# Transposes gathered in groups of eight instead of four, and drains replaced by semaphore waits, in a selective-scan and quantised-matmul kernel

**Profile.** How to read it: one execution, slowest core, us unless ns; L and a number is a source line. 1 busy time by engine, 2 the same in 40 slices (tenths; PEclk the granted TensorE clock), 3 DMA queues, 4 the chain that set the end, 5 groups by cost and what they waited for, 6 DMA issues and landing times.

```text
span 7647.2 us, 27791 instructions; the slowest of 8 cores (7615.2 to 7647.2 us)
## 1 busy us (share of the span) xinstructions
PE 1479.4 (19%) x5594; PEld 530.7 (7%) x5664; DVE 3725.5 (49%) x4392; ACT 1520.3 (20%) x1258; POOL 0.2 (0%) x4
## 2 busy tenths in 40 slices
PE   1000001010003410000002222222222216501551
PEld 0000000000000000000000000000000012201220
DVE  1222222222211113999987888888888740024002
ACT  0000000000000133566542222222222110001000
POOL 0000000000000000000000000000000000000000
PEclk9999999999999555555555555555555558755775
DMA  2455544554455543000012000000000132332333
GB/s 53 64 62 74 66 63 69 66 66 72 63 74 111 164 160 108 20 17 17 17 30 41 17 17 17 17 17 17 17 17 17 40 116 74 99 128 97 94 99 113
DMA packets 450792, 474.71 MB, mean 62 GB/s; under 512 B 263936, under 2 KB 349952, under 8 KB 446240
## 3 DMA queue, kind: packets, MB, share of 16 engines
q1 hardware_dynamic: 450624, 472.93, 28.0%
HBM read 330.10 MB, written 142.75 MB: 62 GB/s over the span
## 4 chain that ended last, share of the span: by engine, by line
issue 27%; DMA 22%; DVE 21%; PE 12%; SPq 10%; ACT 8%; DVEq 1%; ACTq 0%
PE ps_big L914 6%; SPq L221 5%; ACT slab L650 3%; DMA slab<-wq_st 3%; DVE slab L672 3%; DMA fc<-W 3%; DMA fd<-x_all 3%; DMA fa<-x_all 2%; PE ps_tr L271 2%; SPq L291 2%; DMA f16a<-f_st 2%; DMA gd_st<-slab 2%; DVE st L231 2%; DMA slab<-xT_st 2%; ACT wsrep L247 2%
## 5 line engine op out<-in xcount | busy, mean ns | idle before, releaser
L680 DVE TENSOR_TENSOR_SCAN slab<-slab,carry 128x1024 bf16<-128x1024 bf16 x512 | 1174.2, 2335 | 0.0
L650 ACT ACTIVATE slab<-slab,A_sb 128x1024 bf16<-128x1024 bf16 x512 | 556.3, 1139 | 1518.5 <-DMA slab<-gd_st 1185.8
L726 PE MATMUL py<-slab,ident_sb 128*128 128x512 bf16 x1003 | 490.3, 615 | 1290.2 <-DVE slab L689 1289.3
L587 ACT ACTIVATE slab<-fc,bias,A_sb 128x1024 bf16<-128x1024 f32 x512 | 583.0, 1227 | 438.3 <-DVE bias L561 438.3
L618 DVE SCALAR_TENSOR_TENSOR slab<-slab 128x1024 bf16<-128x1024 bf16 x512 | 604.7, 1217 | 6.6 <-ACT slab L587 6.6
L914 PE MATMUL ps_big<-slab 128*128 128x512 bf16 x2006 | 476.8, 400 | 326.5 <-DMA slab<-wq_st 323.9
L672 DVE TENSOR_TENSOR slab<-slab 128x1024 bf16<-128x1024 bf16 x512 | 339.7, 684 | 239.7 <-DMA slab<-gd_st 239.7
L271 PE MATMUL ps_tr<-ident_sb,slab 128*128 128x128 bf16 x1024 | 149.6, 300 | 1398.6 <-DVE slab L264 1246.6
L929 DVE TENSOR_TENSOR fc<-ps_big,wsrep 128x512 f32<-128x512 f32 x64 | 39.7, 682 | 767.2 <-PE ps_big L914 767.2
L689 DVE TENSOR_TENSOR slab<-slab 128x1024 bf16<-128x1024 bf16 x512 | 334.9, 674 | 0.0
L247 ACT ACTIVATE wsrep<-fb,st 128x4096 f32<-128x4096 f32 x16 | 59.3, 3707 | 1384.8 <-DVE st L241 1384.8
(11 more groups left out here) (89 smaller groups left out, 1504.9 us busy)
## 6 DMA issues: line engine op xcount, KB each, us to landing
slab<-wq_st SPq DMA_DIRECT2D x64, 1024.0 KB, 10.8
slab<-xT_st SPq DMA_DIRECT2D x96, 512.0 KB, 3.8
fb<-W SPq DMA_DIRECT2D x128, 256.0 KB, 7.5
wq_st<-slab SPq DMA_DIRECT2D x32, 1024.0 KB, 16.2
fc<-W SPq DMA_DIRECT2D x128, 256.0 KB, 19.1
fa<-x_all SPq DMA_DIRECT2D x32, 512.0 KB, 21.7
xT_st<-slab SPq DMA_DIRECT2D x16, 1024.0 KB, 7.8
fd<-x_all SPq DMA_DIRECT2D x32, 512.0 KB, 22.5
```

Source lines behind the costliest of these rows:

```text
L587: sfin(s.activation(slab[:, qb + k * P : qb + (k + 1) * P], fc[:, 0:P], AF.Exp, scale=A_sb[:, dt * N + n : dt * N + n + 1], bias=bias16[:, ...
L650: sfin(s.activation(slab[:, qb + k * P : qb + (k + 1) * P], slab[:, o_dt_ : o_dt_ + P], AF.Exp, scale=A_sb[:, dt * N + n : dt * N + n + 1]))
L680: return nc.vector.tensor_tensor_scan(slab[:, ph_ : ph_ + P], slab[:, qb + k * P : qb + (k + 1) * P], slab[:, pb_ : pb_ + P], carry[:, dt ...
L726: i = t.matmul(py0[:, qq * QL : (qq + 1) * QL], ident[:], slab[:, pg + qq * QL : pg + (qq + 1) * QL], start=False, stop=(n == N - 1))
```

**Timings so far.**

| | value |
|---|---|
| time, median of 3 runs | 7673.0 us (7670.81 to 7673.27) |
| profiled execution, its own time | 7648.78 us |
| span of the slowest core (core 2) | 7647.2 us |
| spans of all cores | 7615.2 to 7647.2 us |
| busy: TensorE, VectorE, ScalarE | 19%, 49%, 20% of the span |
| L271 transposes of W tiles | x1024, 300 ns each |
| L280 copies of 512 columns | x256, 424 ns each |
| L324 transposes of x tiles | x512, 300 ns each |
| L333 copies of 512 columns | x128, 424 ns each |
| share of the transfer engines busy, 200 to 2385 us | 0.49 to 0.50 |
| granted clock, 200 to 2385 us | 1.00 of full |
| granted clock, 2585 to 2970 us (softplus) | 0.50 of full |

**Reference program.**

```python
# x: (4, 2048, 4096); R = 128, N = 16 states
xp = einsum('bld,rd->blr', x, x_proj_w)
dt_in, B, C = xp[..., :128], xp[..., 128:144], xp[..., 144:]
dt = softplus(einsum('blr,dr->bld', dt_in, dt_proj_w) + dt_proj_b)
dA = exp(dt[..., None] * -exp(A_log))
dBx = dt[..., None] * B[:, :, None, :] * x[..., None]
# scan over l: h = dA_t * h + dBx_t;  y_t = sum_n h * C_t
x = layernorm(x + y + D * x)
# ffn: weight and activations quantised row by row to int8
w_q = round(weight / w_scale);  x_q = round(x / a_scale)
x = layernorm(x + ((x_q @ w_q.T) * scale).astype(float16))
```

**Change tried.** The transpose tile in PSUM, `ps_tr`, grows from 1024 to 2048 bf16 columns a partition. In the prologue TensorE transposes eight tiles instead of four before it signals, and VectorE copies 1024 columns in one instruction instead of 512. The tiles of x use the first 1024 columns, those of W the second. In the softplus stage the drains are gone: each of the four instructions signals a semaphore at its own end, the logarithm waits for the semaphore of the exponential, and the scaling by D follows the product without a wait.

```diff
--- before.py
+++ after.py
@@ -93,7 +93,7 @@
         slab16 = _e(nc.sbuf_tensor("slab16", [128, 4 * 512], F16))
         ps_big = _e(nc.psum_tensor("ps_big", [128, 2048], F32))
         py0 = _e(nc.psum_tensor("py0", [128, 1024], F32))
-        ps_tr = _e(nc.psum_tensor("ps_tr", [128, 1024], BF16))
+        ps_tr = _e(nc.psum_tensor("ps_tr", [128, 2048], BF16))
         m_ld = _e(nc.semaphore("m_ld"))
         m_st = _e(nc.semaphore("m_st"))
         m_v = _e(nc.semaphore("m_v"))
@@ -262,22 +262,23 @@
                 vf2(v.tensor_copy(iq[:], wsrep[:, D // 2 : D]))
                 v.wait_ge(m_v2, C["v2"])
                 vf2(v.tensor_copy(slab[:, o_pwa + D // 2 : o_pwa + D], iq[:]))
-            for g in range(nD // 4):
+            for g in range(max(1, nD // 8)):
+                GK = min(8, nD)
                 @blk.tensor
-                def _(t, g=g):
+                def _(t, g=g, GK=GK):
                     t.wait_ge(m_v2, C["v2"])
-                    for k in range(4):
-                        dt = g * 4 + k
-                        i = t.matmul(ps_tr[:, 512 + k * 128 : 512 + (k + 1) * 128],
+                    for k in range(GK):
+                        dt = g * GK + k
+                        i = t.matmul(ps_tr[:, 1024 + k * 128 : 1024 + (k + 1) * 128],
                                      slab[:, o_pwa + dt * 128 : o_pwa + (dt + 1) * 128],
                                      ident[:], is_transpose=True, start=True, stop=True)
                     inc(i, "t2")
                 @blk.vector
-                def _(v, g=g):
+                def _(v, g=g, GK=GK):
                     v.wait_ge(m_t2, C["t2"])
-                    dst = bass.AP(slab, o_pwb + (4 * g) * 128,
-                                  [[SLAB, 128], [128, 4], [1, 128]])
-                    i = v.tensor_copy(dst, ps_tr[:, 512:1024])
+                    dst = bass.AP(slab, o_pwb + (GK * g) * 128,
+                                  [[SLAB, 128], [128, GK], [1, 128]])
+                    i = v.tensor_copy(dst, ps_tr[:, 1024 : 1024 + GK * 128])
                     i.then_inc(m_v2, 1)
                     C["v2"] += 1
             @blk.sync
@@ -315,22 +316,23 @@
                 v.wait_ge(m_st, C["st"])
                 vfin(v.tensor_copy(xrow_b, xb[:]))
                 pa1_v_snap[tt] = C["v"]
-            for g in range(nD // 4):
+            for g in range(max(1, nD // 8)):
+                GK = min(8, nD)
                 @blk.tensor
-                def _(t, g=g):
+                def _(t, g=g, GK=GK):
                     t.wait_ge(m_v, C["v"])
-                    for k in range(4):
-                        dt = g * 4 + k
+                    for k in range(GK):
+                        dt = g * GK + k
                         i = t.matmul(ps_tr[:, k * 128 : (k + 1) * 128],
                                      slab[:, dt * 128 : (dt + 1) * 128], ident[:],
                                      is_transpose=True, start=True, stop=True)
                     inc(i, "t")
                 @blk.vector
-                def _(v, g=g):
+                def _(v, g=g, GK=GK):
                     v.wait_ge(m_t, C["t"])
-                    dst = bass.AP(slab, D + (4 * g) * 128,
-                                  [[SLAB, 128], [128, 4], [1, 128]])
-                    vfin(v.tensor_copy(dst, ps_tr[:, 0:512]))
+                    dst = bass.AP(slab, D + (GK * g) * 128,
+                                  [[SLAB, 128], [128, GK], [1, 128]])
+                    vfin(v.tensor_copy(dst, ps_tr[:, 0 : GK * 128]))
             @blk.sync
             def _(sy):
                 sy.wait_ge(m_v, C["v"])
@@ -438,10 +440,13 @@
                 if dt >= 1:
                     s.wait_ge(m_st, C["st"])
                     s.wait_ge(m_v, C["v"])
-                s.activation(fa[:, 0:T], ps_big[:, 0:T], AF.Exp, bias=dtb_sb[:, dt : dt + 1])
-                s.drain()
-                s.activation(slab[:, 2 * T + T : 2 * T + T + T], fa[:, 0:T], AF.Ln, bias=1.0)
-                sdone(s)
+                if dt >= 1:
+                    s.wait_ge(m_s, C["s"])
+                sfin(s.activation(fa[:, 0:T], ps_big[:, 0:T], AF.Exp,
+                                  bias=dtb_sb[:, dt : dt + 1]))
+                s.wait_ge(m_s, C["s"])
+                sfin(s.activation(slab[:, 2 * T + T : 2 * T + T + T], fa[:, 0:T],
+                                  AF.Ln, bias=1.0))
                 s_snap[dt] = C["s"]
             @blk.vector
             def _(v, dt=dt, o_xt=o_xt):
@@ -451,13 +456,11 @@
                     v.wait_ge(m_st, C["st"])
                 o_dtt = 2 * T + T
                 o_ut = 2 * T + 2 * T
-                v.tensor_tensor(slab[:, o_ut : o_ut + T], slab[:, o_dtt : o_dtt + T],
-                                slab[:, o_xt : o_xt + T], OP.mult)
-                v.drain()
-                v.tensor_scalar(slab[:, o_ut + T : o_ut + T + L],
-                                slab[:, o_xt + P : o_xt + T],
-                                Dv_sb[:, dt : dt + 1], None, OP.mult)
-                vdone(v)
+                vfin(v.tensor_tensor(slab[:, o_ut : o_ut + T], slab[:, o_dtt : o_dtt + T],
+                                     slab[:, o_xt : o_xt + T], OP.mult))
+                vfin(v.tensor_scalar(slab[:, o_ut + T : o_ut + T + L],
+                                     slab[:, o_xt + P : o_xt + T],
+                                     Dv_sb[:, dt : dt + 1], None, OP.mult))
                 v_snap[dt] = C["v"]
             @blk.sync
             def _(sy, dt=dt):
```

**After the run.** The edit saved 1.6% of the run time.

| | before | after |
|---|---|---|
| time, median of 8 runs each | 7673.45 us | 7552.89 us |
| ratio, 95% interval | | 0.9839 (0.9827 to 0.9852) |
| profiled execution, its own time | 7648.78 us | 7558.07 us |
| span of the slowest core | 7647.2 us | 7556.5 us (core 5) |
| mean span of the eight cores | 7635.4 us | 7537.4 us |

The changed kernel is 1.6% faster, 121 us; the two profiled executions are 91 us apart in their own times and 98 us in the mean span. Where those 98 us lie is shown by the starts of the transfers that open each stage, averaged over the eight cores of each trace. A round is one group of transposes and the copy behind it. "Rounds" is the time in which VectorE ran or awaited the copies of the prologue, "loads" the time in which it awaited loads of W or x there.

The account below looks back on a forecast made before the run. The prediction took the prologue to be one serial chain per core, with nothing overlapping where the change acts. It took 115 us there plus 7 in softplus, 122 off 7673, to 7551; it predicted 7553 us, range 7527 to 7590.

Parts of the forecast that it names:

- nothing overlaps in the prologue: Prologue: store, next loads, reduce or cast, transposes and copies form one serial chain per core, so time saved ends the kernel earlier.
- a pair of groups gains 0.57 to 0.62 us: Prologue: two rounds of four cost 2.53 us, one of eight about 1.96; 192 pairs give 109 to 119 us, taken as 115.
- the copy behind eight transposes start 0.05 us sooner at the full clock: Prologue: at full clock, eight transposes could start their copy some 0.05 us sooner than in the late stage at lower clock.
- the softplus stage gives 0.2 to 0.3 us in each of 32 steps: Softplus stage: removing drains from the chain saves 0.2 to 0.3 us a step, 6 to 10 us, taken as 7.
- the transfers take the gain back: Prologue loads: landing later, 3 us more for each of 48 blocks, about 7695 us; a small part expected, no separate chance.

**Why the time fell by 1.6%, and what the prediction had right.**

The prediction was 7553 us and the measured time is 7552.89. The direction, the mechanism and the place were right; that the number fits within a microsecond is luck. The eight timed runs of each kernel spread over 20 and 32 us; the terms forecast summed to 122 us and those seen in the traces to 118, with one too high and one too low; and the two traced executions differ by 98 us only.

**The main cause is that 192 pairs of dependent rounds in the serial prologue became 192 single rounds.** TensorE transposes, VectorE copies, TensorE waits for the copy: a round of four tiles takes 1.26 us and one of eight 1.96, so a pair gains 0.57 us, 109 us over the prologue. Of the 0.57, 0.51 are one handshake less (signal, wait and the start of a group) and 0.06 one copy instruction less: with eights copied by two instructions of 512 columns the round took 2.02 us. Measured in the traces as VectorE's copies and the waits for their transposes, the rounds went from 485.5 to 376.7 us, and the prologue from 2226.1 to 2128.7. With the groups of eight alone the kernel took 7552.86 us against 7634.72 on the same chip, 82 us less (by the interval of the ratio 59 to 116), with the same 377 us of rounds.

**That nothing overlaps in the prologue, so that each microsecond of a round is one of the end: right in the order of the steps, and nearly so in size.** The store is issued after the last copy and the next load only behind the store. In the traces, groups of two instead of four made the rounds 219 us longer and the prologue 218. But the timed kernel grew by 189 us only (interval 177 to 213), and with the eights alone it fell by 82 where the rounds fell by 109. So most of a microsecond saved or added in a round reaches the end; that all of it does isn't shown.

**That a pair of groups gains 0.57 to 0.62 us, 115 us in all: a little too high.** The step that was off is the one that let the copy behind eight transposes start 0.05 us sooner at the full clock. The stage with eights in the kernel before ran at a granted clock of 0.50 (1.2 GHz), the prologue runs at 1.00 (2.4 GHz), and in both the copy starts 1.12 us after the first transpose. The rounds gained 109 us, the lower bound.

**That the softplus stage gives 0.2 to 0.3 us in each of 32 steps, 7 us in all: right, 9 us.** A step fell by 0.29 us: 0.17 between product and scaling, of which 0.08 was the gap at the drain and the rest is that the scaling now begins before the product has ended; 0.08 before the store, 0.06 before the product; and 0.02 us lost where the semaphore wait replaced ScalarE's drain. With this part alone the stage took 387 us against 396, and the whole kernel was the same within the measurement (ratio 0.9983, interval 0.9961 to 1.0006), so the 9 us rest on the traces.

**That the transfers take the gain back, by up to 3 us for each of 48 blocks: not in that size.** The waits for loads rose by 11 us in the first pair of traces. They rose by 6 us in a second execution of the changed kernel and fell by 1 us with groups of two; on another chip they were 1215 and 1223 us in two kernels with groups of four, 1228 and 1215 us in two with groups of eight. That is no more than two kernels with the same groups differ by. In the traces up to about 12 us were given back, and the shortfall of the two timed comparisons above, 27 and 30 us, leaves room for some more; the 144 us of 3 us a block are excluded.

**What stays open.** The terms seen in the traces are 109 and 9 us, 118 us in all, and the timed runs give 121 and, in a second comparison, 124 us. But the stages of the two first traces differ by 98 us only, with 11 us more waiting for loads and 8 us more in the last stage. The last stage, which the change doesn't touch, took 1367 us in all three traces with groups of eight and one wide copy, and 1358 to 1363 in the five others, so some 4 to 10 us seem to be lost there; the cause was not looked into. The profiled execution of the kernel before, at 7648.8 us, lay below all of its eight timed runs (7666.0 to 7686.2), that of the changed kernel among its own. So the 20 us between 98 and 118 are probably a matter of which execution was profiled; in which stage the slower executions of the kernel before spend them wasn't seen.

**The place of the tiles: no part of it.** The change also moves the tiles of W to the second 2 KB of a PSUM tile twice as large. With groups of four and only that move, the rounds took 485.7 us and the kernel was unchanged (ratio 1.0018, interval 0.9997 to 1.0038).

**What to carry to other kernels.**

Where two engines hand a buffer back and forth on a serial chain, price the round and not the instructions: read the time from one copy to the next at two group sizes, and the fixed part falls out. Here rounds of 2, 4 and 8 tiles took 0.91, 1.26 and 1.96 us, a fixed 0.56 us and 0.175 us a tile, so halving the number of rounds was worth 0.56 us for each one removed, and nearly all of it was the handshake: two copy instructions in one round cost only 0.06 us more than one wide copy. Before counting such a saving, see in the timeline that the next transfer is issued only behind the last step of the chain, and even then allow for a part that does not reach the end: with the eights alone 27 of 109 us were missing in the timed runs and with groups of two 30 of 219, though none with the whole change. And replace a drain between independent instructions by nothing at all, since there the second can start before the first ends.

**What the runs showed of the hardware.**

Eight 128x128 bf16 transposes took the same time at both levels of the granted clock. The two stretches are rounds of the changed prologue on core 5 and rounds of the late stage of the kernel before on core 2; the columns are the stretch, its length, busy us (x instructions) of TensorE, its weight loads, VectorE, ScalarE and GpSimd, the granted clock, the transfer share and GB/s:

```profile
657.40:665.10 7.70, 4.05 (x32) 3.10 (x32) 2.74 (x4) 0.00 (x0) 0.00 (x0) 1.00 0.01 2
```

```profile
6245.00:6253.00 8.00, 4.04 (x32) 3.09 (x32) 2.77 (x4) 0.00 (x0) 0.00 (x0) 0.50 0.00 0
```

32 transposes were busy for 4.05 us at 2.4 GHz and 4.04 us at 1.2 GHz. The ends of matmuls are modelled in the trace, but the copy that waits for them is not, and it started 1.12 us after the first transpose in both. In these chained groups of eight the clock bought nothing, so it has no part in the price of such a round.

VectorE's copy from PSUM took 291 ns for 256 bf16 columns, 424 for 512 and 692 for 1024: 0.52 ns a column and about 157 ns fixed. The Trainium skill, page "VectorE: DVE Perf Modes", section "The perf-mode tier table (the rule you actually need)", caps copies from PSUM at twice the base rate. At one column a cycle as the base rate and the page's 0.96 GHz, that is an estimate of 0.52 ns a column; the traces agree, with (692 - 424) / 512 = 0.52 ns.
